# Value-product passes and item parts that keep the last assignment of row halves to PSUM banks

## The edit

Before, every product half began with halves and banks in the first assignment, and waited for the last pass of the half before. Now the first pass of a half takes the assignment with which the half before ended, and that wait is gone; the wait of the second pass stays. Item parts trade at odd parts only (parts 1 and 2 share an assignment, as do 3 and 4), with waits on `part` at parts 1, 3 and 5 in place of parts 1 to 5. The matmuls are as many as before.

```diff
@@ -886,7 +886,7 @@
-            halves = guards = 0
+            halves = guards = turned = 0
@@ -975,19 +975,20 @@
                     else:
-                        if k >= 1:
-                            tensor.wait_ge(sb.h("part"), 5 * (i - ENDS[0]) + k)
+                        if k % 2 == 1:
+                            tensor.wait_ge(sb.h("part"), turned)
                         for dc in PART_DC[k]:
                             for y in range(2):
-                                half = (lo, hi)[(y + k) % 2]
+                                half = (lo, hi)[(y + (k + 1) // 2) % 2]
                                 lhs, rhs = lhs_rhs(half, dc, y)
                                 last = tensor.matmul(
                                     banks(i)[y], lhs, rhs,
                                     start=(dc == 0 and k == 0),
-                                    stop=(dc == NDC - 1 and k == 5),
+                                    stop=(dc == NDC - 1 and whole(i, k)),
                                     tile_position=(half.start, 0))
-                        if k < 5:
+                        if k % 2 == 0:
                             last.then_inc(sb.h("part"), 1)
+                            turned += 1
@@ -1033,8 +1034,6 @@
                     if k == 0:
                         tensor.wait_ge(sb.h("exp"), steps[-1] + 1)
-                        if halves >= 1:
-                            tensor.wait_ge(sb.h("pv"), halves)
                         if steps[0] % KC == 0:
@@ -1045,7 +1044,7 @@
                     for n in steps:
                         kc = n % KC
                         for half in (lo, hi):
-                            hh = (half.start // 64 + k) % 2
+                            hh = (half.start // 64 + k + halves) % 2
```

## The computation

```python
def attn(x):                                   # x: (4, 4096, 1024), 16 heads of 64
    qkv = (x @ Wqkv + bqkv).reshape(B, S, 3, H, D)
    q, k = rope(q), rope(k)
    w = softmax(einsum('bhqd,bhkd->bhqk', q, k) / sqrt(64))
    out = einsum('bhqk,bhkd->bhqd', w, v) @ Wo + bo
    return layernorm(x + out) * gamma + beta
x = x + attn(layernorm(x))
x = x + gelu(layernorm(x) @ w1 + b1) @ w2 + b2      # w1: (1024, 4096)
```

## The kernel as it stood

| what | value |
|---|---|
| time, median of 3 runs | 1672.92 us (1672.41 to 1675.97) |
| profiled execution: its own time, span of its slowest core | 1677.59 us, 1676.1 us |
| spans of the eight cores | 1662.8 to 1676.1 us |
| mean granted TensorE clock of the cores | 0.984 to 0.990 |
| TensorE busy | 1563.0 us (93%) |
| ScalarE busy | 1267.5 us (76%) |
| score matmuls, L1024 | 2,048, mean 379 ns |
| product matmuls, L1051 | 4,096, mean 378 ns |
| exponentials, L1202 | 1,024, mean 1118 ns |

### One profiled run, no edit

How to read it: one execution, slowest core, us unless ns; L and a number is a source line. 1 busy time by engine, 2 the same in 40 slices (tenths; PEclk the granted TensorE clock), 3 DMA queues, 4 the chain that set the end, 5 groups by cost and what they waited for, 6 DMA issues and landing times.

```text
span 1676.1 us, 35901 instructions; the slowest of 8 cores (1662.8 to 1676.1 us)
## 1 busy us (share of the span) xinstructions
PE 1563.0 (93%) x11876; PEld 785.3 (47%) x11876; DVE 652.9 (39%) x913; ACT 1267.5 (76%) x1288; POOL 432.7 (26%) x420
## 2 busy tenths in 40 slices
PE   3898999898999999788999999999999989999997
PEld 1443555454555554333445554555555434444443
DVE  3895577444443666100542354221632123410001
ACT  3464999798999999999999998999999933350210
POOL 0564243243311243003301421001424031032101
PEclk9999999999999999999999999999999999999999
DMA  9987665989822344324547764435566587593512
GB/s 225 285 227 195 179 155 146 150 125 134 141 89 80 118 132 122 86 58 87 132 97 185 182 154 132 139 122 174 151 198 220 182 263 244 170 301 124 164 38 76
DMA packets 140556, 259.10 MB, mean 155 GB/s; under 512 B 41824, under 2 KB 84960, under 8 KB 136288
## 3 DMA queue, kind: packets, MB, share of 16 engines
q1 hardware_dynamic: 97472, 168.70, 33.4%
q0 software_dynamic: 42912, 88.09, 24.1%
HBM read 214.52 MB, written 77.73 MB: 174 GB/s over the span
## 4 chain that ended last, share of the span: by engine, by line
PE 68%; ACT 11%; DMA 8%; issue 6%; DVE 6%; SPq 1%; ACTq 0%; DVEq 0%; POOL 0%; POOLq 0%
PE ps L1051 19%; PE ps L984 19%; PE ps L1077 12%; ACT ring L1202 10%; PE ps L1024 9%; PE ps L1121 3%; DMA wbuf<-wv 3%; PE ps L974 2%; DMA rec_s<-rec 1%; DMA recb<-rec_s 1%; DMA csn<-pre_s 1%; SPq L800 1%; DMA pre_s<-csn 1%; PE ps L1095 1%; PE ps L997 1%
## 5 line engine op out<-in xcount | busy, mean ns | idle before, releaser
L1202 ACT ACTIVATE ring<-ps,negB_t 128x1024 bf16<-128x1024 f32 x1024 | 1097.3, 1118 | 80.6 <-PE ps L1024 63.9
L1051 PE MATMUL ps<-ring,v_tm 64*65 64x512 bf16 x4096 | 623.6, 378 | 1.1 <-ACT ring L1202 0.5
L1024 PE MATMUL ps<-qao,k_fm 64*128 64x512 bf16 x2048 | 414.6, 379 | 36.6 <-ACT ring L1202 35.5
L1051 PEld LDWEIGHTS ps<-ring,v_tm 64*65 64x65 bf16 x4096 | 245.6, 107 | 220.9 <-issue 94.2
L1024 PEld LDWEIGHTS ps<-qao,k_fm 64*128 64x128 bf16 x2048 | 126.1, 94 | 167.0 <-issue 100.0
L984 PE MATMUL ps<-k_fm,wbuf 64*128 64x512 bf16 x1376 | 198.8, 379 | 3.3 <-DVE csn L1363 3.1
L1363 DVE COPY csn<-ps 128x1024 f32<-128x1024 f32 x48 | 58.8, 1225 | 244.4 <-PE ps L984 233.3
L671 POOL TENSOR_TENSOR sq_t<-stg 128x512 bf16<-128x512 bf16 x48 | 54.4, 1133 | 241.3 <-DVE stg L1265 238.8
L984 PEld LDWEIGHTS ps<-k_fm,wbuf 64*128 64x128 bf16 x1376 | 80.9, 94 | 71.6 <-issue 37.3
L1461 DVE TENSOR_TENSOR pvcb<-ps,pvcb 128x1024 f32<-128x1024 f32 x8 | 9.8, 1222 | 214.5 <-PE ps L1077 193.4
L1250 DVE TENSOR_SCALAR rope_t<-ps,bkq_s 128x512 f32<-128x512 f32 x36 | 27.2, 755 | 141.8 <-PE ps L984 141.7
(11 more groups left out here) (168 smaller groups left out, 1778.2 us busy)
## 6 DMA issues: line engine op xcount, KB each, us to landing
wbuf<-w1b_s SPq DMA_DIRECT2D x54, 512.0 KB, 4.4
pre_s<-csn SPq DMA_DIRECT2D x48, 512.0 KB, 5.2
lnT<-ln_s POOLq DMA_DIRECT2D x20, 1024.0 KB, 6.0
k_fm<-pre_s SPq DMA_DIRECT2D x27, 512.0 KB, 6.8
k_fm<-x SPq DMA_DIRECT2D x24, 512.0 KB, 12.3
csn<-pre_s SPq DMA_DIRECT2D x21, 512.0 KB, 8.2
csn<-csk SPq DMA_DIRECT2D x32, 256.0 KB, 3.0
csn<-snk SPq DMA_DIRECT2D x32, 256.0 KB, 4.1
```

The lines of the kernel that those rows point to most:

```text
L1024: last = tensor.matmul(ps[:, b:b + 512], k_fm[half, p * S + kc * 128:p * S + kc * 128 + 128], q_t[half, (j % 2) * 512:(j % 2) * 512 + 512] ...
L1051: last = tensor.matmul(pv_b[hh][0:65, :], v_tm[half, v0:v0 + 65], ring[half, r0:r0 + 512], start=(kc == 0 and k == 0), stop=(kc == KC - 1 ...
L1202: scalar.activation(ring[:, (n % RING) * 1024:(n % RING) * 1024 + 1024], ps[:, b:b + 1024], AF.Exp, bias=negB_t[:, p:p + 1], scale=0.125). ...
```

## On the chip

Run time went down by 0.65%.

| what | before | after |
|---|---|---|
| time, median of 6 runs each | 1672.66 us | 1663.34 us |
| ratio, 95% interval | | 0.9935 (0.992 to 0.9951) |
| profiled execution: its own time, span of the slowest core | 1677.59, 1676.1 us | 1661.52, 1660.0 us |
| spans of the eight cores | 1662.8 to 1676.1 us | 1649.0 to 1660.0 us |

The kernel is faster by 0.65%, which is 10.9 us of 1672.66 (8.2 to 13.4). The medians differ by 9.3 us because that of after includes two runs with a lower granted clock (0.81 to 0.92 on one die or both; 1662.21 us without them), and every ratio here leaves such runs out, while the medians of the experiments include them.

A forecast was written before the change was run, and what follows sets the result against it. TensorE was taken to set the pace, except ScalarE between 660 and 860 us; step 6's 9.4 to 11.5 us over 104 cycles, less a little, made about 9.5 us, so 1663.4 us, range 1658 to 1668.5.

The forecast's parts named there:

- The wait of step 6: Products of step 6 in a cycle with item parts: removing their wait gains 0.09 to 0.11 us, 9.4 to 11.5 us over 104 cycles.
- this discount: Cycles where a transposition or norm matmul already fills step 6's gap, plus VectorE and DMA stalls in projections: a little off.
- The other removed waits: Item parts, and products in steps 0, 2 and 4: waits behind work of half a microsecond and more, counted as nothing.
- Between 660 and 860 us: Stretch said to have no item parts, ScalarE setting the pace, 378 matmuls as 189 steps: nothing gained there.
- ScalarE caps nothing elsewhere: Claim that ScalarE does not cap the gain, since its exponentials come every 1.00 us in the 660 to 860 us stretch.
- The changed order of halves: Item parts 2 and 3: gaps of 0.1 us or more at pass seams, twice in some 100 cycles, 20 us back: 1683 us.
- The total of 1663.4 us: Whole kernel: about 9.5 us gained; chance 0.88 for faster by over 0.2%.

## Afterwards

### Why the prediction held, and where it missed

The main cause: TensorE waited in step 6 of a cycle for its own product pass, with only one pair of scores between them, and the change took that wait away. Step 6 went from 164.6 to 155.5 us in sum, 9.1 us beside a gain of 10.9 us in the whole time (0.65%, interval 0.49% to 0.80%). With the products' wait put back in all steps and nothing else altered, step 6 took 164.8 us and the kernel 0.9979 of the time before; with it put back in every step but this one, 155.4 us and 0.9936.

- **The wait of step 6 costs 0.09 to 0.11 us in 104 cycles, some of them filled by other work.** The mechanism was right. Its two factors were each off, and by luck made up for each other: the step fell by 0.12 us (median 1.20 to 1.08), but in 73 cycles with item parts, in which it fell from 87.4 to 78.8 us in sum. In 36 further cycles, 34 of them with item parts, a norm matmul (one that adds up squares for a norm) stands between scores and products and had hidden the wait already: 55.5 us before and after. The prediction named this discount and took it for small; it was a third of the cycles with item parts. Step 6 of the other 19 cycles gave 0.5 us.
- **The other removed waits were counted as nothing.** This step missed. For the products it held: with their waits in steps 0, 2 and 4 put back the time stayed that of the change. For the item parts it did not: their change alone gave 0.9977 of the time before (0.9964 to 0.9989). The prediction looked at ordinary steps, where products stand between two parts. Where a block of 32 steps begins, the products of steps 0 and 1 are left out, part 2 waited one pair of scores behind part 1, and step 2 took 1.40 us; it now takes 1.29. Step 2 lost 3.0 us in sum (146.6 to 143.6), 2.6 of them at the 32 block starts. With the wait of part 2 alone put back step 2 returned to 146.7 us.
- **Between 660 and 860 us there are no item parts, ScalarE sets the pace with an exponential every 1.00 us, nothing is gained, and ScalarE caps nothing elsewhere.** Nearly so, from a reading that was a little off. Four items lie in the last 63 us of that stretch, so 107 cycles with item parts reach a step 6, not 104. And 189 steps in 200 us are 1.06 us each: steps 6 and 7 take 1.10 and 1.20 us there, longer than an exponential needs. The 160 steps from step 419 on that are truly without items went from 167.8 to 167.3 us, and took 167.9 in the two kernels that kept the products' wait in step 6. So 0.5 us came from where none was counted. TensorE's waits on the exponentials grew only from 35.5 to 38.2 us.
- **The changed order of halves might open gaps at the seams between passes.** No such gap came: where 20 us were feared, steps 1 to 5 have a median of 1.08 us before and after, and the sums of steps 3 to 5 differ by 0.3 us at most.
- **The total of 1663.4 us.** That the median of 1663.34 lies within 0.1 us of it is luck: about 9.5 us were forecast, the ratio gives 10.9, and the two steps add up to 12.1, with 3.0 from a place that was counted as zero. Whether the difference of 1.2 us between steps and ratio is more than the scatter of single executions is open; the interval of the ratio, 8.2 to 13.4 us, holds both.

Why does such a wait cost anything, with no other engine in it? A matmul is recorded with a median of 376 ns, while five pairs take 1.08 us, 0.216 us a pair: in the stream the end of one pair lies under the next. The Trainium skill, page "TensorE: Matmul & The Clock Gate", section "Step-by-step: what each phase is for", says the same of the array: the drain of one matmul overlaps the filling for the next, which is what makes the stream dense. The trace agrees, with 0.216 us a pair beside 376 ns a matmul. A wait for the last matmul of a pass asks for its completion, and one pair of scores does not cover that wholly. In the kernel before, the pass that step 6 waited for is this one:

```profile
903.78 0.61 PE L1051 MATMUL ps<-ring,v_tm 64*65 64x512 bf16 x4
```

Its recorded end is 904.39 us. The scores behind it start at 904.21, and the waiting products at 904.54, 0.15 us after that end; 0.22 us behind the scores, as in the stream, would be 904.43. The same 0.15 us stand between the end of a pass and the matmuls that wait for it in step 7 (905.59 to 905.74) and at item part 2 of a block's start (935.26 to 935.41). So the pair of scores covers the recorded end of the pass, at 904.39, but not the whole 0.15 us behind it. The profile models the ends of matmuls, and no run divides these 0.15 us, so what they consist of stays open.

Waits remain that this change cannot take: step 7 still trades and still takes 1.20 us (166.1 us in sum before, 165.8 after). The Trainium skill, page "TensorEngine Tiling (Array Packing)", section "Restrictions and Gotchas", says that different row tiles cannot access one PSUM bank at the same time, and that the software must see to their synchronization. No run here shows what a trade without a wait would do, since every kernel kept a wait at each trade.

### What to carry to other kernels

Where two row halves of TensorE take turns at two banks, let each pass begin with the assignment that the last one ended with: half of the products' trades go (of an item's five, two), and with them their waits, with the same matmuls. What a wait of TensorE on its own work costs depends on what stands between: 0.11 to 0.12 us here with one pair of 64-row matmuls of 512 columns between, nothing measurable with an item part or products there as well. So look for it where the order is thinnest, where blocks begin and in steps with less work than the usual ones, and look under "issue" in the profile. That share shows where such waits are, not what they cost: it fell by 37.8 us for 10.9 us of time.

### What the runs showed that was not expected

A wait put back where its matmul has long ended is free as far as the runs resolve it: with the products' three waits of steps 0, 2 and 4 put back, the median of these steps stayed at 1.08 us. And where a norm matmul, which has waits of its own, stands between the scores and the products, the wait of step 6 was hidden wholly: 55.5 us in 36 cycles with it and without. One such step before (L997 is the norm matmul) and one after (L998):

```profile
580.39 0.41 PE L1024 MATMUL ps<-qao,k_fm 64*128 64x512 bf16 x2
580.73 0.39 PE L997 MATMUL ps<-sq_s,gsel 128*32 128x512 bf16 x1
581.05 1.05 PE L1051 MATMUL ps<-ring,v_tm 64*65 64x512 bf16 x8
...
575.63 0.41 PE L1025 MATMUL ps<-qao,k_fm 64*128 64x512 bf16 x2
575.96 0.39 PE L998 MATMUL ps<-sq_s,gsel 128*32 128x512 bf16 x1
576.28 1.05 PE L1050 MATMUL ps<-ring,v_tm 64*65 64x512 bf16 x8
```

In both the products start 0.32 us behind the norm matmul.
